# Retention: value columns as weights, decayed scores moving, and keys packed two heads to a 32-row tile

**Trace summary.** How to read it: one execution, slowest core, us unless ns; L and a number is a source line. 1 busy time by engine, 2 the same in 40 slices (tenths; PEclk the granted TensorE clock), 3 DMA queues, 4 the chain that set the end, 5 groups by cost and what they waited for, 6 DMA issues and landing times. The chain is left out here.

```text
span 3430.1 us, 38770 instructions
## 1 busy us (share of the span) xinstructions
PE 2487.2 (73%) x12628; PEld 1544.5 (45%) x12668; DVE 2347.0 (68%) x5882; ACT 1599.9 (47%) x2966; POOL 831.2 (24%) x414
## 2 busy tenths in 40 slices
PE   5967995788888886589951112688889778886457
PEld 4964663333434333389840111322222456675335
DVE  4454334499999998311268998688888699999531
ACT  3121112566666652111215774578878545554211
POOL 2000000567677774167500000000000011111022
PEclk9868997899999998689975555789999887787578
DMA  1121001202011110511200000144435400000221
GB/s 54 19 84 47 1 1 32 99 0 89 11 50 49 50 50 0 153 45 40 66 12 0 1 0 2 66 146 152 148 120 185 130 1 1 1 1 1 87 113 55
DMA packets 81797, 185.39 MB, mean 54 GB/s; under 512 B 35197, under 2 KB 52827, under 8 KB 76251
## 3 DMA queue, kind: packets, MB, share of 16 engines
q1 hardware_dynamic: 75452, 170.66, 14.7%
q0 software_dynamic: 6144, 12.25, 1.1%
HBM read 166.00 MB, written 24.77 MB: 56 GB/s over the span
## 5 line engine op out<-in xcount | busy, mean ns | idle before, releaser
L2078 POOL TENSOR_TENSOR mam_st<-mam_du,mam_b_rows 128x1536 f32<-128x1536 f32 x128 | 439.5, 3441 | 171.9 <-PE mam_ysum L2147 171.4
L2308 DVE TENSOR_TENSOR_SCAN mam_st<-mam_da,mam_st 128x512 f32<-128x512 f32 x384 | 441.1, 1204 | 35.9 <-ACT mam_da L2248 18.2
L2147 PE MATMUL mam_ysum<-mam_st,held_ident 128*128 128x512 f32 x768 | 387.0, 644 | 2.2 <-DVE mam_st L2314 2.2
L1714 ACT ACTIVATE cod_hp<-cod_up,cod_b 128x512 f32<-128x512 f32 x512 | 316.8, 704 | 81.8 <-PE cod_up L1575 81.8
L2248 ACT ACTIVATE mam_da<-mam_delta,mamw_decay 128x508 f32<-128x508 f32 x384 | 254.1, 683 | 184.6 <-DVE mam_st L2308 149.7
L2429 POOL TENSOR_TENSOR att_probs<-att_se,att_neg 128x1536 f32<-128x1536 f32 x16 | 55.1, 3444 | 927.1 <-DVE att_neg L2634 927.1
L2314 DVE TENSOR_TENSOR mam_st<-mam_st,mam_c_ps 128x1536 f32<-128x1536 f32 x128 | 224.4, 1753 | 17.1 <-PE mam_c_ps L2142 13.7
L2147 PEld LDWEIGHTS mam_ysum<-mam_st,held_ident 128*128 128x128 f32 x768 | 159.2, 207 | 169.4 <-issue 162.3
L558 DVE SCALAR_TENSOR_TENSOR held_h<-x_dn,held_gate,held_h 128x192 f32<-128x192 f32 x256 | 89.1, 411 | 182.7 <-PE x_dn L525 181.0
L2634 DVE MATCH_REPLACE8 att_neg<-att_top,att_neg 128x128 f32<-128x128 f32 x768 | 201.2, 275 | 0.2
L1856 DVE TENSOR_TENSOR cod_hp<-cod_hp,cod_gate 128x512 f32<-128x512 f32 x256 | 163.2, 679 | 46.0 <-ACT cod_hp L1714 45.5
(11 more groups left out here) (539 smaller groups left out, 5485.8 us busy)
## 6 DMA issues: line engine op xcount, KB each, us to landing
cod_wide_gates<-gate_scratch SPq DMA_DIRECT2D x128, 512.0 KB, 3.8
mam_b_rows<-b_scratch SPq DMA_DIRECT2D x32, 1024.0 KB, 7.3
slot_scratch<-in_slot_fresh SPq DMA_DIRECT2D x2, 3860.0 KB
sw_w<-in_L_w SPq DMA_DIRECT2D x1, 6144.0 KB
gr_w<-in_L_w SPq DMA_DIRECT2D x1, 5376.0 KB
gr_w<-in_L_w SPq DMA_DIRECT2D x1, 4608.0 KB
sw_w<-in_L_w SPq DMA_DIRECT2D x1, 4608.0 KB
gr_rows<-slot_scratch SPq DMA_DIRECT2D x40, 96.5 KB, 1.9
```

Source lines behind the costliest of these rows:

```text
L1714: nc.scalar.activation(hp[step % HOLD][:, j, :], up[u % BANKS][:], ACT.Gelu_apprx_tanh, bias=b1[:, sub * HT + f:sub * HT + f + 1]).then_in ...
L2078: nc.gpsimd.tensor_tensor(st[it % N_ST][:], du[r % 2][:], along(b_rows[:, p % RING, n % PIECE, :], 1, [P, MC, MT]), ALU.mult)\
L2147: last = nc.tensor.matmul(ysum[:, c, :], m.ident[:], st[it % N_ST][:, c, :], start=False, stop=(it % DS == DS - 1))
L2308: nc.vector.tensor_tensor_scan(fs, fa, fs, 0.0, ALU.mult, ALU.add).then_inc(scanned, 1)
```

**Old kernel.**

- time, median of 3 runs: 3436.31 us (3427.36 to 3438.37)
- profiled execution: span: 3430.1 us
- TensorE busy, whole span: 2487.2 us (73%)
- retention's score matmuls, first to last start: 56.0 to 202.1 us
- TensorE busy in 66 to 120 us: 53.44 of 54.00 us
- VectorE busy in 66 to 120 us: 21.57 of 54.00 us
- ScalarE busy in 66 to 120 us: 10.29 of 54.00 us
- decayed-score multiplies, mean of one: 550 ns, 64 of them
- output matmuls, busy: 47.4 us in 384 passes

**Task.**

```python
q, k, v = proj(Wq, bq), proj(Wk, bk), proj(Wv, bv)      # [m, 12, 128, 16]
decay = 1.0 / (1.0 + abs(i[:, None] - i[None, :]))       # [128, 128]
retention = jnp.einsum('mhsd,mhtd->mhst', q, k) * decay
out = jnp.einsum('mhst,mhtd->mhsd', retention, v) + k
out = (out - mean(out, (2, 3))) / jnp.sqrt(var(out, (2, 3)) + 1e-5)
return out.reshape(m, s, e)
```

**Patch.** The output matmuls swap their operands: 32 value columns (a head's 16 and the next 16, with 16 columns of zeros behind the last head) are the weights, and the 128x128 decayed scores move. Four heads write four quarters of the partitions of one bank, into the free last 128 columns of the score banks. ScalarE copies this turned result to SBUF, and three transposes on TensorE turn it back. The keys are packed two heads to a 32-row tile: two groups in place of three, and the queries have zeros in the half of the other head, so a score matmul has 32 rows. In TensorE's order the projection of keys and values moves behind the outputs.

```diff
+KG = 2
+KEY_OF = (0, 0, 1)
-        k = s.sb("k", [P, HG, P])
-        kv = [s.sb(f"kv{i}", [P, 2 * D]) for i in range(2)]
+        k = s.sb("k", [P, KG, P])
+        kv = [s.sb(f"kv{i}", [P, 2 * D + HD0]) for i in range(2)]
+        turned_o = s.sb("turned_o", [P, HG, P])
...
-            def projections(b):
+            def query_keys(b):
-                for wqk, ps, kept, made in ((wq, q_ps, q_kept, q_made), (wk, k_ps, k_kept, k_made)):
+                for wqk, ps, kept, made, n in ((wq, q_ps, q_kept, q_made, HG), (wk, k_ps, k_kept, k_made, KG)):
                     pe.wait_ge(kept, b)
-                    for g in range(HG):
+                    for g in range(n):
...
+            def values(b):
                 pe.wait_ge(kv_kept, b)
                 for c in range(2):
                     last = nc.tensor.matmul(kv_ps[:, 0:2 * D], m.xt[:, c, at], wkv[:, c, :],
...
-                        at = slice(32 * j, 32 * j + HD0)
-                        last = nc.tensor.matmul(sc[:, j, g * P:(g + 1) * P], k[at, g, :], q[at, g, :],
+                        at = slice(32 * j, 32 * j + 2 * HD0)
+                        last = nc.tensor.matmul(sc[:, j, g * P:(g + 1) * P], k[at, KEY_OF[g], :], q[at, g, :],
...
             def outputs(b):
                 pe.wait_ge(ret_ready, b + 1)
                 pe.wait_ge(kv_kept, b + 1)
+                pe.wait_ge(ot_kept, b)
+                pe.wait_ge(padded, 1)
+                for g in range(HG):
+                    for j in range(HJ):
+                        at = D + (g * HJ + j) * HD0
+                        last = nc.tensor.matmul(sc[32 * j:32 * j + 32, g, HG * P:], kv[b % 2][:, at:at + 32],
+                                                ret[:, j, g * P:(g + 1) * P], start=True, stop=True)
+                last.then_inc(ot_ready, 1)
+
+            def turn(b):
+                pe.wait_ge(ot_kept, b + 1)
                 pe.wait_ge(o_added, b)
                 pe.wait_ge(mean_kept, sum(e <= b - 1 for e in ends))
                 pe.wait_ge(eps_added, sum(e <= b - 2 for e in ends))
                 for g in range(HG):
-                    for j in range(HJ):
-                        hd = slice((g * HJ + j) * HD0, (g * HJ + j + 1) * HD0)
-                        last = nc.tensor.matmul(o_ps[:, hd], ret[:, j, g * P:(g + 1) * P],
-                                                kv[b % 2][:, D + hd.start:D + hd.stop], start=True, stop=True)
+                    last = nc.tensor.transpose(o_ps[:, g * P:(g + 1) * P], turned_o[:, g, :], m.ident[:])
                 last.then_inc(o_ready, 1)
...
                 if b + 1 < NB:
-                    projections(b + 1)
+                    query_keys(b + 1)
                 outputs(b)
+                if b + 1 < NB:
+                    values(b + 1)
+                turn(b)
...
+            def keep_turned(b):
+                act.wait_ge(ot_ready, b + 1)
+                act.wait_ge(o_ready, b)
+                nc.scalar.activation(turned_o[:], sc[:, 0:HG, HG * P:], ACT.Copy).then_inc(ot_kept, 1)
...
                 if b + 1 < NB:
                     keep_qk(b + 1)
+                keep_turned(b)
...
-                nc.vector.tensor_tensor(o[:, b], o_ps[:, 0:D].rearrange("p (h d) -> p h d", d=HD0),
+                nc.vector.tensor_tensor(o[:, b], o_ps[:, 0:HG * P].rearrange("p (h d) -> p h d", d=32)[:, :, 0:HD0],
```

More of the change, by code:

```diff
@@ L905, in retention_stage @@
         names = ("q_made q_kept k_made k_kept kv_made kv_kept sc_ready ret_ready o_ready o_added "
-                 "rs_ready mean_ready mean_kept rsq_ready var_ready eps_added std_ready normed stored back_in dve").split()
+                 "rs_ready mean_ready mean_kept rsq_ready var_ready eps_added std_ready normed stored back_in dve "
+                 "ot_ready ot_kept padded").split()
         (q_made, q_kept, k_made, k_kept, kv_made, kv_kept, sc_ready, ret_ready, o_ready, o_added,
-         rs_ready, mean_ready, mean_kept, rsq_ready, var_ready, eps_added, std_ready, normed, stored, back_in, dve) = (
-             s.sem(n) for n in names)
+         rs_ready, mean_ready, mean_kept, rsq_ready, var_ready, eps_added, std_ready, normed, stored, back_in, dve,
+         ot_ready, ot_kept, padded) = (s.sem(n) for n in names)
         block = s.block()
@@ L935, in projections @@
                     last.then_inc(made, 1)
+            def values(b):
+                at = slice(b * P, (b + 1) * P)
                 pe.wait_ge(kv_kept, b)
@@ L968, in means @@
                 pe.wait_ge(rs_ready, i + 1)
-                nc.tensor.matmul(o_ps[:, 256:256 + n], mean_w[:], rs[:].rearrange("p b h -> p (b h)")[:, 0:n],
+                nc.tensor.matmul(o_ps[:, 384:384 + n], mean_w[:], rs[:].rearrange("p b h -> p (b h)")[:, 0:n],
                                  start=True, stop=True).then_inc(mean_ready, 1)
@@ L975, in variances @@
                 pe.wait_ge(o_added, min(ends[i] + 2, NB))
-                nc.tensor.matmul(o_ps[:, 320:320 + n], mean_w[:], rsq[:].rearrange("p b h -> p (b h)")[:, 0:n],
+                nc.tensor.matmul(o_ps[:, 432:432 + n], mean_w[:], rsq[:].rearrange("p b h -> p (b h)")[:, 0:n],
                                  start=True, stop=True).then_inc(var_ready, 1)
             pe.wait_ge(w_in, 128)
-            projections(0)
+            query_keys(0)
+            values(0)
             for b in range(NB):
@@ L995, in keep_qk @@
             def keep_qk(b):
-                for dst, ps, bias, made, kept in ((q, q_ps, bq, q_made, q_kept), (k, k_ps, bk, k_made, k_kept)):
+                for dst, ps, bias, made, kept, n in ((q, q_ps, bq, q_made, q_kept, HG),
+                                                     (k, k_ps, bk, k_made, k_kept, KG)):
                     act.wait_ge(made, b + 1)
                     act.wait_ge(sc_ready, b)
-                    for g in range(HG):
+                    for g in range(n):
                         last = nc.scalar.activation(dst[:, g, :], ps[:, g * P:(g + 1) * P], ACT.Identity,
@@ L1024, in biased @@
                 v.wait_ge(o_added, max(b - 1, 0))
-                nc.vector.tensor_tensor(kv[b % 2][:], kv_ps[:, 0:2 * D], bkv[:], ALU.add).then_inc(kv_kept, 1)
+                if b >= 2:
+                    v.wait_ge(ot_ready, b - 1)
+                nc.vector.tensor_tensor(kv[b % 2][:, 0:2 * D], kv_ps[:, 0:2 * D], bkv[:], ALU.add).then_inc(kv_kept, 1)
             def decayed(b):
@@ L1050, in centre @@
                 x, part = o[:, batches(i)], sq[:, 0:n]
-                mean = o_ps[:, 256:256 + n * H0].rearrange("p (b h) -> p b h", h=H0)
+                mean = o_ps[:, 384:384 + n * H0].rearrange("p (b h) -> p b h", h=H0)
                 v.wait_ge(mean_ready, i + 1)
@@ L1062, in scaled @@
                 x = o[:, batches(i)]
-                spread = o_ps[:, 320:320 + n * H0].rearrange("p (b h) -> p b h", h=H0)
+                spread = o_ps[:, 432:432 + n * H0].rearrange("p (b h) -> p b h", h=H0)
                 v.wait_ge(var_ready, i + 1)
@@ L1073, in add_back @@
                 nc.vector.tensor_tensor(m.h[:, batches(i), :], m.h[:, batches(i), :], back[:, batches(i), :], ALU.add)
+            for x in kv:
+                last = nc.vector.memset(x[:, 2 * D:], 0.0)
+            last.then_inc(padded, 1)
             v.wait_ge(w_in, 128)
@@ L3198, in turned, with query_heads, key_heads @@
         return w.reshape(2, DC, -1).transpose(1, 0, 2)
-    def heads(w):
-        w = w.reshape(w.shape[:-1] + (HG, HJ, HD0))
-        return np.concatenate([w, np.zeros_like(w)], -1).reshape(w.shape[:-3] + (HG * P,))
+    def query_heads(w):
+        w = w.reshape(w.shape[:-1] + (H0, HD0))
+        out = np.zeros(w.shape[:-2] + (HG, HJ, 2, HD0), np.float32)
+        for h in range(H0):
+            g, j = divmod(h, HJ)
+            out[..., g, j, int(g == 1 or g == 2 and j >= 2), :] = w[..., h, :]
+        return out.reshape(w.shape[:-2] + (HG * P,))
+    def key_heads(w):
+        w = w.reshape(w.shape[:-1] + (H0, HD0))
+        out = np.zeros(w.shape[:-2] + (KG, HJ, 2, HD0), np.float32)
+        for j in range(HJ):
+            for half in range(2):
+                out[..., 0, j, half, :] = w[..., j + HJ * half, :]
+                out[..., 1, j, half, :] = w[..., 2 * HJ + j % 2 + 2 * half, :]
+        return out.reshape(w.shape[:-2] + (KG * P,))
     def tiles(w):
@@ L3208, in layout @@
          "types": rows(x["L0_tok_token_type_emb_table"])}
-    L["L0_wq"], L["L0_wk"] = turned(heads(x["L0_attn_Wq"].T)), turned(heads(x["L0_attn_Wk"].T))
+    L["L0_wq"], L["L0_wk"] = turned(query_heads(x["L0_attn_Wq"].T)), turned(key_heads(x["L0_attn_Wk"].T))
     L["L0_wkv"] = turned(np.concatenate([x["L0_attn_Wk"], x["L0_attn_Wv"]], 0).T)
-    L["L0_bq"] = heads(x["L0_attn_bq"]).reshape(HG, P).T
-    L["L0_bk"] = heads(x["L0_attn_bk"]).reshape(HG, P).T
+    L["L0_bq"] = query_heads(x["L0_attn_bq"]).reshape(HG, P).T
+    L["L0_bk"] = key_heads(x["L0_attn_bk"]).reshape(KG, P).T
     L["L0_bkv"] = rows(np.concatenate([x["L0_attn_bk"], x["L0_attn_bv"]]))
```

(8 more changed lines are left out.)

**Estimate beforehand.** TensorE was taken to bound the retention loop, busy 53.44 of 54.00 us. About 32 us saved at the old clock, less 6 us of waiting on VectorE, gave 26 us and 3410 us, range 3385 to 3428.

**Outcome.** Faster: a run takes 1.6% less time than it did.

The changed kernel takes 3378.61 us (median of 4 runs, 3373.52 to 3380.26) against 3431.84 us before on the same chip (median of 4 runs, 3424.34 to 3438.37): 53.2 us less. The ratio is 0.9843, with a 95% interval of 0.983 to 0.9856. The profiled spans are 3378.4 and 3430.1 us.

The account below looks back on a forecast made before the run.

Parts of the forecast that it names:

- The direction and the place: Whole kernel: faster by over 0.3%, chance 0.83, with the gain in the retention loop, which TensorE bounds.
- the clock's term of the sum: Retention loop: at the old clock of 0.76 to 0.89, 26 us saved at full clock becomes about 32.
- the way to end slower: Retention loop: quarter-array matmuls and new waits halve the clock throughout, 12 us a batch, kernel 3476 us; slower had chance 0.05.
- The saving per batch at full clock: Retention loop: net 1.65 us saved from a batch of 7.63 us, 26 us over 16 batches.
- The outputs: Output matmuls of a batch: 24 passes into four column tiles fall from 3.0 to 1.1 us, saving 1.9.
- The transposes: Turning the outputs back on TensorE: three transposes add six passes, 0.7 us a batch.
- The key projection: Key projection of a batch: 8 passes in place of 12, saving 0.47 us.
- VectorE hold TensorE up for 6 us in all: Retention loop: the decay multiply needs 2.1 us, only 2.3 us of projections cover it; 6 us lost where VectorE also normalizes.
- ScalarE's copy hides behind the keys-and-values projection: After the outputs of a batch: the copy, some 0.8 us with its hand-over, adds no time.
- the later layers together absorbed next to nothing: After the retention loop: its stage ends before the next begins, so nothing absorbs the 26 us.

**Why the prediction was wrong in its size.**

The kernel became 53.2 us faster; 26 us were forecast, with 3385 us as the low end, and 3378.61 us lies under it. The direction and the place were right.

- The main cause of the measured outcome: the retention loop went from 154.0 to 99.1 us, about half of it by the granted clock and half by cheaper passes. The clock's half was shown by itself: the kernel before, with nothing altered but 128 columns moving through its output matmuls in place of 16 (and the room for them), has a loop of 127.1 us at a clock of 0.99, 26.9 us shorter than the 154.0 us at 0.79. From there to 99.1 us, another 28.0, are the cheaper passes at the same clock.
- The step that failed is the clock's term of the sum. The forecast held the mean clock of the kernel before (0.76 to 0.89) as a given for the new kernel, so that the clock only stretched a saving of 26 us at full clock to about 32. But that clock was made by the very matmuls that the change replaces: in two slow batches cut by steps it was full during the output matmuls with their 16 moving columns and 0.50 behind them, with TensorE busy throughout. The term was put at 6 us; the clock by itself measured 26.9. Only a fall of the clock was weighed, as the way to end slower; a rise was not.
- A busy row of the profile does not tell apart two kinds of work behind which the granted clock differs: with 16 columns moving TensorE was busy in 150.22 of 154.01 us and had 0.79, with 128 columns in 123.31 of 127.10 us and had 0.99, in 1205 passes both times. The Trainium skill, TensorE: Matmul & The Clock Gate, section What's actually happening, says that a clock gate sets the array's rate by how busy it has been. If busy meant these rows, both kernels would have the same clock; they do not, and the measurement decides.
- The saving per batch at full clock came out as forecast: 1.65 us, and 7.63 less 5.92, or 1.71, measured. In part that is luck, as its terms were off in both directions. The outputs saved 1.9 us (2.68 to 0.80), as forecast, but from other lengths (3.0 to 1.1 was assumed). The transposes cost 0.42 us, not 0.7: each shows as one pass and not two. The key projection saved 0.36 us from start to start (1.34 to 0.98), where 0.47 was forecast, and keys and values took 0.10 us longer in their new place (1.29 to 1.39), for which nothing was put. With the swap kept and only the packing of the keys undone, the loop takes 105.8 us in place of 99.1, so the packing by itself is worth 0.42 us a batch; the key projection takes 1.44 us there, 0.10 more than before.
- The forecast had VectorE hold TensorE up for 6 us in all, as fewer projections cover its decay multiply in batches in which it also normalizes. That wait does not show: in such a batch the multiply ends at 110.71 us, and the outputs start at 111.56. The waits and the matmuls of the group means together grew by about 1 us, by an estimate: after, the loop exceeds 16 batches of 5.92 us by 4.4 us, and at full clock with the old passes (the kernel with 128 columns moving) it exceeds 16 batches of 7.73 us by 3.4 us.
- ScalarE's copy hides behind the keys-and-values projection, as forecast, and the later layers together absorbed next to nothing: the next layer starts 52.3 us sooner and the span is 51.7 us shorter.

Left open: what makes the clock stay up behind some 16-column sets, and what makes the scan layer take some 6 us more in two of the five executions, that with 128 moving columns and that with the packing alone. The new order (keys and values behind the outputs) was not run by itself; the clock does not need it, since the kernel with 128 columns moving has the old order.

**What to carry to other kernels.**

Where TensorE is nearly always busy and its granted clock is still below 1, cut the clock by steps of one iteration, and see behind which matmuls it falls; a change to those can be worth the clock as well as their own time. Before trusting a clock for the kernel after, ask whether the change touches what made it. Widening the moving side of suspicious matmuls, with columns that are thrown away, is a cheap test of it, and here it was a gain by itself.

**What was not expected of the hardware.**

- With 128x128 float32 weights a set of 24 passes takes 2.68 us at full clock with 16 columns moving and 2.77 us with 128 (62.69 to 65.46): eight times the columns for 0.09 us.
- A kernel that streams more columns was 20.9 us faster: its retention loop had a clock of 0.99 in place of 0.79.
- A 128x128 float32 transpose shows as one pass: three cost 0.42 us, where twelve two-pass matmuls in four column tiles cost 0.80.
